# Two of the four first context pieces loaded through ScalarE's DMA queue

### What is the reference?

```python
x = x + _L0_xattn_ref(_layernorm(x, axis=-1), ctx_4096, ctx_4096, L0_xattn_Wt, ...)
x = x + _L0_ffn_ref(_layernorm(x, axis=-1), L0_ffn_weight_q, L0_ffn_fp8_scales, L0_ffn_bias)
x = x + _L1_xattn_ref(_layernorm(x, axis=-1), ctx_4096, L1_xattn_Wq, L1_xattn_Wk, L1_xattn_Wv, L1_xattn_Wo)
x = x + _L1_ffn_ref(_layernorm(x, axis=-1), L1_ffn_kernel, L1_ffn_bias)

# in _L1_xattn_ref
hidden = jnp.concatenate([context, latents], axis=1)
k = (hidden @ Wk.T).reshape(b, s_len, KV, HD)
v = (hidden @ Wv.T).reshape(b, s_len, KV, HD)
```

### What was edited?

SyncE issues pieces 0 and 2 only; ScalarE's queue issues pieces 1 and 3, between key block 0 and key block 1. The same bytes go to the same places, each piece still has its own semaphore, and no engine's arithmetic is reordered.

```diff
                 sp.dma_start(consts_sb[:, 0:2 * P], consts[:, 0:2 * P]).then_inc(const_in, 16)
                 rows_in(cs, ctx, 0, c_in)
-                for u in range(KC):
+                for u in range(0, KC, 2):
                     context_in(u)
                 sp.dma_start(consts_sb[:, 2 * P:], consts[:, 2 * P:]).then_inc(const_rest_in, 16)
...
                 act.dma_start(chunk(kv_raw, 0, KV_UNIT), chunk(w_kv, 0, KV_UNIT)).then_inc(w_in[0], 16)
+                for u in range(1, KC, 2):
+                    of, at = CTX_PARTS[u]
+                    act.dma_start(hid_raw[of][:, at], ctx_quads[of, :, at]).then_inc(ctx_in[u], 16)
                 act.dma_start(chunk(kv_raw, 1, KV_UNIT), chunk(w_kv, 1, KV_UNIT)).then_inc(w_in[1], 16)
```

### What does the profiler show before the change?

How to read it: one execution, slowest core, us unless ns; L and a number is a source line. 1 busy time by engine, 2 the same in 40 slices (tenths; PEclk the granted TensorE clock), 3 DMA queues, 4 the chain that set the end, 5 groups by cost and what they waited for, 6 DMA issues and landing times.

```text
span 402.9 us, 6396 instructions
## 1 busy us (share of the span) xinstructions
PE 390.3 (97%) x2148; PEld 326.7 (81%) x2148; DVE 271.6 (67%) x529; ACT 209.7 (52%) x517; POOL 179.2 (44%) x163
## 2 busy tenths in 40 slices
PE   8999999999999999999999999999999999999991
PEld 7778797789888888888888888878888888878891
DVE  2898969568353457523567568678687678868887
ACT  3874548735233315354587566556466465564330
POOL 0697756964200000283335244245536465365422
PEclk9999999999999999999999999999999999999998
DMA  8999825154446999699967673663927649221122
GB/s 256 397 395 411 321 87 195 41 149 169 131 126 192 307 399 300 212 330 343 307 205 190 165 191 84 193 151 107 248 81 188 164 152 253 88 48 41 26 62 78
DMA packets 46239, 78.40 MB, mean 195 GB/s; under 512 B 4736, under 2 KB 29696, under 8 KB 45312
## 3 DMA queue, kind: packets, MB, share of 16 engines
q1 hardware_dynamic: 45776, 77.39, 61.5%
q10 hardware_dynamic: 432, 0.62, 0.5%
HBM read 45.48 MB, written 29.36 MB: 186 GB/s over the span
## 4 chain that ended last, share of the span: by engine, by line
PE 77%; DVE 9%; DMA 4%; SPq 3%; ACT 3%; issue 2%; POOL 1%; POOLq 0%; DVEq 0%; ACTq 0%
PE psum L105 15%; PE psum L107 15%; PE psum L106 15%; PE psum L1616 6%; PE psum L1644 5%; PE psum L1646 5%; PE psum L1645 5%; DMA q_scratch<-stage 3%; PE psum L1529 2%; PE psum L1531 2%; PE psum L1530 2%; DMA hid_raw<-in_ctx_quads 2%; PE psum L1471 2%; PE psum L1689 2%; SPq L316 1%
## 5 line engine op out<-in xcount | busy, mean ns | idle before, releaser
L534 POOL TENSOR_TENSOR probs<-probs,small_all 128x1024 f32<-128x1024 f32 x32 | 60.6, 1894 | 80.5 <-DVE small_all L1158 80.5
L754 ACT ACTIVATE probs<-psum,small_all 128x256 f32<-128x256 f32 x128 | 59.2, 484 | 3.8 <-DVE small_all L1151 3.8
L763 ACT CAST p_t<-psum 128x512 fp32r<-128x512 f32 x64 | 34.5, 592 | 36.5 <-PE psum L1616 36.5
L1170 DVE TENSOR_TENSOR o_t<-psum,o_t 96x512 fp32r<-96x512 f32 x32 | 22.0, 686 | 43.5 <-ACT o_t L770 43.5
L1083 DVE SCALAR_TENSOR_TENSOR stage<-psum,stage 128x512 fp32r<-128x512 f32 x24 | 16.6, 691 | 40.4 <-ACT stage L723 40.4
L1163 DVE TENSOR_TENSOR p_t<-psum,p_t 128x512 fp32r<-128x512 f32 x64 | 40.8, 679 | 0.0
L1151 DVE TENSOR_REDUCE small_all<-psum 128x4 f32<-128x1024 f32 x32 | 38.8, 1212 | 2.1 <-PE psum L107 1.5
L105 PE MATMUL psum<-hid_hi,q_hi 128*128 128x512 f32 x96 | 38.2, 398 | 0.0
L107 PE MATMUL psum<-hid_hi,q_lo 128*128 128x512 f32 x96 | 37.5, 391 | 0.0
L105 PE MATMUL psum<-k_t,q_t 96*128 96x256 f32 x128 | 37.5, 293 | 0.0
L106 PE MATMUL psum<-hid_lo,q_hi 128*128 128x512 f32 x96 | 37.5, 390 | 0.0
(11 more groups left out here) (204 smaller groups left out, 1022.6 us busy)
## 6 DMA issues: line engine op xcount, KB each, us to landing
q_t<-q_scratch SPq DMA_DIRECT2D x32, 384.0 KB, 8.4
q_scratch<-stage SPq DMA_DIRECT2D x24, 384.0 KB, 7.3
v_scratch<-stage_v SPq DMA_DIRECT2D x16, 384.0 KB, 3.7
k_t<-k_scratch SPq DMA_DIRECT2D x8, 768.0 KB, 6.0
val<-v_scratch SPq DMA_DIRECT2D x8, 768.0 KB, 4.4
k_scratch<-stage SPq DMA_DIRECT2D x12, 384.0 KB, 3.5
q_raw<-in_w_q SPq DMA_DIRECT2D x6, 512.0 KB, 9.1
q_scratch<-stage SPq DMA_DIRECT2D x24, 128.0 KB, 7.5
```

The source lines that it names most:

```text
L534: nc.gpsimd.tensor_tensor(probs[j % 3][:], probs[j % 3][:], rinv[j % 2][:].unsqueeze(2).to_broadcast([P, G, 2 * P]), ALU.mult)\
L754: ins = nc.scalar.activation(probs[j % 3][:, h, :], scores(j)[:, h, :], ACT.Exp, bias=neg_max[j % 2][:, h:h + 1], accum_out=rsum[j % 2][:, ...
L763: nc.scalar.copy(p_t[j % 2][:, HI, c, :], bank(PT_BANK[c])).then_inc(pt_hi, 1)
```

### How long did it take before?

| what | value |
|---|---|
| median of 3 runs | 405.12 us (404.94 to 405.84) |
| the profiled execution's own time | 404.98 us |
| its span | 402.9 us |
| TensorE (PE) busy | 390.3 us, 97% |
| VectorE (DVE) busy | 271.6 us, 67% |
| ScalarE (ACT) busy | 209.7 us, 52% |
| GpSimd (POOL) busy | 179.2 us, 44% |
| from 0 to 8 us: PE busy, DMA rate | 6.96 us, 219 GB/s |
| from 8 to 13 us: PE busy, DMA rate | 4.66 us, 398 GB/s |
| from 13 to 20 us: PE busy, DMA rate | 7.00 us, 395 GB/s |

### What did the forecast say?

Bound in the first 13 us by input arrival, then ScalarE's serial chain: 10.15 + 0.62 + 0.62 puts key block 1 at 11.4 us, the second projection about 0.6 us late, 0.4 us reaching the end: 405.5 us, range 404.6 to 406.4.

### What happened to the run time?

About level: a run takes 0.20% more time than it did.

| kernel | median | runs |
|---|---|---|
| before | 404.79 us (403.84 to 406.82) | 22 |
| changed | 405.81 us (404.52 to 407.0) | 22 |

The ratio is 1.0020, 95% interval 1.0011 to 1.0029: 0.8 us slower, between 0.45 and 1.2 us. (The two medians lie 1.0 us apart; the ratio is what the text goes by.)

A forecast was written before the change was run, and what follows sets the result against it.

The forecast's parts named there:

- The step on the arrivals: Context loads, evenly shared queues: piece 1 lands near 6.5 us, piece 0 near 8.6, piece 2 near 10.1.
- The step on the casts: ScalarE before key block 1: one cast of 0.62 us more, so that block at 11.4 us instead of 10.7.
- The step on what reaches the end: From second projection to kernel end: of a start about 0.6 us late, 0.4 us reaches the end, TensorE being 97% busy.
- That ScalarE would run without gaps: ScalarE's early casts: gapless from 7.9 us, winning TensorE's 0.66 us of idle, giving 404.5 us; no separate chance given.

The follow-up runs named there:

- exchanged: Against the changed kernel, the pairs of pieces swapped queues: ScalarE's carries 0 and 2, SyncE's 1 and 3; 406.14 us, ratio 1.0031 to the kernel before.

### Why the prediction came out as it did

The forecast was a small loss of 0.4 us with 405.5 us as the likeliest time; measured were 405.81 us and a ratio of 1.0020 (1.0011 to 1.0029), 0.8 us. The direction and the mechanism held; two terms of the sum were mis-sized. That the likeliest time came within 0.3 us is in part luck: the loss was forecast at half its size, but it was added to 405.12 us, a median of three runs, where 22 runs of the kernel before gave 404.79 us. The ratio also lies right on the line between the likeliest class (within 0.2%) and the next (slower by more), so it favours neither.

**The main cause.** Key block 1 is cast later, so TensorE starts its second projection later. ScalarE casts the context pieces in the order 0, 1, 2, 3 and only then key block 1, for which the second projection waits. With pieces 1 and 3 in ScalarE's DMA queue they arrived at 7.0 and 8.4 us, piece 0 at 8.65 and piece 2 at 10.05 us. So two casts instead of one stood behind the last arrival, key block 1 was cast at 11.10 instead of 10.70 us, and the second projection started at 13.21 instead of 12.81 us. With the very same load instructions, taking the last piece to arrive first, so that four casts stand behind it, gave a ratio of 1.0050 (1.0030 to 1.0070), clear of the changed kernel's; part of that came with a lower TensorE clock, but the two executions that kept the clock took 406.63 and 406.69 us, above all 11 of the kernel before on that chip (404.43 to 406.22 us). So the order of the casts has a price. Taking the pieces in their order of arrival brought key block 1 to 10.85 us, although the last piece landed 0.25 us later, and gave 1.0009 (0.9998 to 1.0020); that this is less than the changed kernel's 1.0020 fits, but the intervals overlap.

**The step on the arrivals held in its outcome.** It took the two queues to share the engines about evenly and put piece 1 near 6.5, piece 0 near 8.6 and piece 2 near 10.1 us; they came at 7.0, 8.65 and 10.05 us. The middle figure is two errors that cancel: piece 1 was 0.5 us late, while the DMA rate from 4 to 6 us fell from 380 to 272 GB/s, and pieces 0 and 3 needed up to 1.65 us behind it and not 2.2 us. The Trainium skill ("DMA: Bandwidth & Descriptors", Queues, rings and completion order) says that each engine takes turns between the queues that have work, which fits pieces 0 and 3, one from each queue, landing within 0.2 us of each other. The Trainium skill says in the section "Issuing engines are not separate DMA queues" of the same page that issuing from several engines only saves the time of issuing. The trace agrees: the rest of `consts` was issued 1.3 us earlier and landed 0.2 us earlier, and the last piece landed 0.1 us earlier.

**The step on the casts was mis-sized.** It added 0.62 us for each of two casts to 10.15 us and got 11.4 us, and from that a start 0.6 us late. Casts in a row start 0.52 us apart (10.05 us, and key block 1 two casts later at 11.10 us), and 10.05 + 1.05 is 11.1 us: 0.40 us of delay and not 0.6.

**The step on what reaches the end was mis-sized too.** It let 0.4 of 0.6 us through, for no better reason than that TensorE is 97% busy. Little takes the delay up in the first 155 us: the changed kernel is 0.34 us behind at 20 and 25 us and 0.25 us at 155 us. There TensorE can come to wait for ScalarE, for 0 to 1.05 us in seven profiles, so the end of a single execution no longer shows a delay of 0.25 us. Four needless copies ahead of key block 1 in the kernel before started the second projection 2.56 us late and, with a lowered clock, had TensorE 4.05 us behind at 24 us; the time grew by 2.6 us (1.6 to 3.5 us), so a good part of a delay gets through, and whether all of it does is open. With a start 0.40 us late one expects at most about 0.4 us of loss from this chain, and the lower end of the measured interval is 0.45 us. What the rest of the 0.8 us is, was not shown: the start itself is known only to some tenths, as landings differ between executions. The kernel with key block 1's load put back ahead of the pieces cast it at 10.73 us, on time, and still measured 1.0016 (1.0001 to 1.0030), so the split of the loads may have a price of its own; no run tried SyncE's earlier issue of its later loads by itself.

**The rivals.** That the lateness of key block 1's own load did it is ruled out: it landed at 9.9 us and was not waited for. That ScalarE would run without gaps, and the time fall to 404.5 us, failed at the first cast: piece 0 came at 8.67 us instead of 7.90.

### What carries over to other kernels?

Here a second DMA queue made no bandwidth (397 GB/s before and 404 after from 8 to 10 us); it changed the order of arrival. When loads are moved to one, write down when each piece will land and compare that with the order in which the first consumer takes them: pieces 1 and 3 arrived early but stood behind 0 and 2 in the order, which gained nothing, and one more cast behind the last arrival started the second projection 0.40 us late. For effects of a few tenths of a microsecond, follow one operation through both traces and let many timed runs decide the total, since the two profiled spans here had the opposite sign.

### What did the runs show of the hardware?

- A slow stretch of DMA early on. In the kernel before the rate was 380 GB/s from 4 to 6 us, 249 from 6 to 8 and 397 from 8 to 10, at a busy share of about 1. With a context piece early in ScalarE's queue it came sooner: 272 GB/s (changed), 239 (order of arrival) and 229 (exchanged) from 4 to 6 us. With key block 1 kept ahead of the pieces that stretch had 379 GB/s, and the one after it 310. Two more executions with the loads of the kernel before gave 388 and 353 GB/s, then 278 and 232. So it fits the first context pieces and not a fixed time; why they are slow at first was not tried.
- That stretch now falls on the rows of `cs`: they took 6.1 us (changed), 6.5 us (order of arrival) and 6.8 us (exchanged) to land instead of 5.5 us (5.3 and 4.9 us in the two further executions with the loads of the kernel before).
- Casts of 128x512 from f32 to fp32r on ScalarE show 0.62 us each, but in a row they start 0.52 us apart: two from 10.05 us on, and the next at 11.10 us.
- A wait of 2.33 us on TensorE, behind four needless copies and after a stretch in which it was busy for 0.85 of 2 us, was followed by a granted clock of 0.54 from 15 to 18 us, that is nearly all at the lower level of 1.2 GHz, and 0.84 from 18 to 20 us; in the changed kernel, with waits of up to 0.76 us up to 10.2 us, it stayed at 1.00. It did not fall alike in each execution: the mean granted clock was 0.989 to 0.991 in five of six and 0.994 in the sixth. The Trainium skill ("TensorE: Matmul & The Clock Gate", Part 1) says that the default state is the throttled one and that activity lifts it; this stretch agrees.
